# Attention and FFN layer on eight cores: weights loaded by heads of the first stage, a third score slot in some stages, last FFN in two token halves

**Trace summary.** The page is one execution under the profiler, slowest core; times in us unless marked ns, Lnnn a source line. Parts: engine busy times, 40 slices in busy tenths (PEclk is TensorE's granted clock), DMA queues, the critical chain, the costliest instruction groups (busy, mean ns, idle before and its releaser), DMA issues.

```text
span 1921.8 us, 45323 instructions; the slowest of 8 cores (1911.6 to 1921.8 us)
## 1 busy us (share of the span) xinstructions
PE 1662.2 (86%) x15492; PEld 844.1 (44%) x15762; DVE 788.8 (41%) x1638; ACT 1296.5 (67%) x1729; POOL 488.6 (25%) x661
## 2 busy tenths in 40 slices
PE   2369999999899999999899999999898999987854
PEld 1134445444444445445444445445444445444421
DVE  3143434343374434344264534354255524431224
ACT  0126687787846688778845688778855678787951
POOL 1112413122142413113132423113123322213101
PEclk9689999999999999999999999999999999999977
DMA  8744544243174836154064725343245734331123
GB/s 168 124 85 112 122 121 107 49 134 78 38 173 92 170 86 143 41 124 102 21 163 97 182 62 167 54 117 93 38 125 119 165 78 137 77 89 45 19 67 105
DMA packets 331757, 196.53 MB, mean 102 GB/s; under 512 B 288975, under 2 KB 305359, under 8 KB 331024
## 3 DMA queue, kind: packets, MB, share of 16 engines
q1 hardware_dynamic: 326656, 184.64, 40.7%
q0 software_dynamic: 4080, 8.92, 2.9%
q10 hardware_dynamic: 800, 0.05, 0.0%
HBM read 85.00 MB, written 33.55 MB: 62 GB/s over the span
## 4 chain that ended last, share of the span: by engine, by line
PE 62%; issue 12%; ACT 9%; DVE 8%; DMA 3%; SPq 3%; POOL 2%; another core or an unknown queue 0%; DVEq 0%; ACTq 0%; POOLq 0%
PE psS L492 25%; PE psS L524 13%; PE psF L492 12%; PE psO L548 11%; ACT s_probs L726 7%; DVE s_xln L677 3%; DMA s_xr<-x 2%; ACT s_ct L739 2%; DVE s_st L663 2%; DVE s_xr L691 1%; SPq L473 1%; DVE s_combn L652 1%; DMA s_xlnT<-s_xln 1%; POOL s_xr L789 1%; PE psS L587 1%
## 5 line engine op out<-in xcount | busy, mean ns | idle before, releaser
L726 ACT ACTIVATE s_probs<-psS 128x1024 bf16<-128x1024 f32 (+2 forms) x1280 | 1071.4, 894 | 460.4 <-PE psS L524 456.1
L783 POOL TENSOR_TENSOR s_probs<-s_probs,s_tril 128x256 bf16<-128x256 bf16 x512 | 334.6, 674 | 1293.8 <-ACT s_probs L726 1293.7
L548 PEld LDWEIGHTS psO<-s_v,s_probs 128*128 128x128 bf16 x8704 | 348.9, 98 | 210.4 <-issue 78.0
L548 PE MATMUL psO<-s_v,s_probs 128*128 128x65 bf16 x8704 | 372.6, 194 | 44.2 <-DVE s_combn L652 22.5
L524 PE MATMUL psS<-s_q,s_k 64*128 64x512 bf16 (+3 forms) x1280 | 375.7, 352 | 39.2 <-ACT s_probs L726 21.1
L524 PE MATMUL psS<-s_qx,s_k 64*128 64x512 bf16 (+3 forms) x1280 | 375.7, 352 | 30.1 <-ACT s_probs L726 29.1
L492 PE MATMUL psS<-s_xlnT,s_wqk 128*128 128x512 bf16 x1163 | 304.8, 383 | 10.7 <-issue 6.8
L492 PE MATMUL psF<-s_xlnT,s_wqk 128*128 128x512 bf16 x754 | 202.2, 389 | 51.8 <-DMA s_xlnT<-s_xln 45.7
L492 PE MATMUL psS<-s_wv,s_xlnT 128*128 128x512 bf16 x810 | 206.4, 381 | 6.9 <-issue 6.3
L647 DVE RECIPROCAL s_rc<-psO 128x4 f32<-128x4 f32 x256 | 45.6, 178 | 338.9 <-PE psO L548 337.6
L492 PEld LDWEIGHTS psS<-s_xlnT,s_wqk 128*128 128x128 bf16 x1248 | 107.8, 98 | 163.0 <-issue 61.5
(11 more groups left out here) (63 smaller groups left out, 962.7 us busy)
## 6 DMA issues: line engine op xcount, KB each, us to landing
s_xr<-x SPq DMA_DIRECT2D x66, 512.0 KB, 5.8
out<-s_xr SPq DMA_DIRECT2D x64, 512.0 KB, 3.5
s_xl<-x SPq DMA_DIRECT2D x62, 512.0 KB, 4.9
s_qx<-s_q SPq DMA_DIRECT2D x256, 64.0 KB, 2.0
s_k<-s_kst SPq DMA_DIRECT2D x512, 32.0 KB, 1.9
s_wqk<-wqk_p POOLq DMA_DIRECT2D x8, 512.0 KB, 18.1
s_wv<-wv_r POOLq DMA_DIRECT2D x2, 1024.0 KB, 19.9
s_ow<-ow_r POOLq DMA_DIRECT2D x2, 1024.0 KB, 39.4
```

Of the source, the lines that this page charges most:

```text
L548: mm = e.matmul(psO[:, t * 65:(t + 1) * 65], P[:, o:o + 128], s_v[:, (kt * NH + h) * 65:(kt * NH + h + 1) * 65], start=first and j == 0 an ...
L726: e.activation(s_probs[(a % 2) * 2 + j][:, c0:c1], psS[:, o + c0:o + c1], AF.Exp, bias=0.0, scale=0.125).then_inc(expd, 1)
L783: e.tensor_tensor(dg, dg, tri, ALU.mult).then_inc(masked, 1)
```

**Timings so far.**

| quantity | value |
|---|---|
| median of three runs (lowest, highest) | 1924.74 us (1920.87, 1927.96) |
| profiled execution: its own time, span of its slowest core | 1923.33 us, 1921.8 us |
| spans of the eight cores | 1911.6 to 1921.8 us |
| busy share of the span: TensorE, ScalarE, VectorE, GpSimd | 86%, 67%, 41%, 25% |
| TensorE busy in 0 to 25, 25 to 50, 50 to 75, 75 to 100 us | 0.00, 12.65, 7.05, 15.21 us |
| DMA share in the same stretches | 0.85, 0.92, 1.03, 0.44 |
| TensorE busy in 200 to 300 and 400 to 500 us | 94.45, 90.28 us |
| TensorE busy in 1880 to 1900 and 1900 to 1922 us | 9.45, 8.24 us |

**Reference program.**

```python
def attn(x):                       # x: 32 x 2048 x 1024, f32
    qkv = (x @ attn_w.T + attn_b).reshape(b, n, 16, 192).transpose(0, 2, 1, 3)
    q, k, v = split(qkv, 3, axis=-1)
    scores = einsum('bhki,bhqi->bhkq', k, q) / sqrt(64)
    probs = softmax(where(key <= query, scores, -10000.0), axis=2)
    out = einsum('bhkq,bhkl->bhql', probs, v).transpose(0, 2, 1, 3).reshape(b, n, 1024)
    return out @ out_w.T + out_b

def ffn(x):
    s = einsum('btd,dm->btm', x, Win) + bin_
    h = relu(s[..., None] * W1 + b1)
    g = einsum('btmh,mh->btm', h, W2) + b2
    return einsum('btm,md->btd', g, Wout) + bout

x = x + attn(layernorm(x))
x = x + ffn(layernorm(x))
```

**Patch.** Weights: only the first Q/K block is loaded ahead, once the third token tile is in; the first half of V follows after the transposes, in two parts, the next two Q/K blocks after the keys and queries of head pair 0 are in place, and the rest one piece at a time after the masks of the heads of stage 0. Each head pair has its own semaphore for the swaps of queries and keys. In stage 0 the V chains of stage 1 come ahead of its Q/K chains, and the Q/K chains of pair 4 ahead of the V chains of heads 8 to 15. In stages of group 3 a third score slot is made of chain banks 1 and 2, chains get bank 0 alone, and at most one chain or short product ends in a round; the output projection and FFN of the last stage have all three banks. The FFN of the last stage runs in two passes of 256 tokens. An exponential is run once at the start on ScalarE (left out of the diff below, with the relaxed width of the chain's output).

```diff
@@ -60,12 +60,12 @@
         C[min(n, len(C) - 1)][5].extend(side)
 
     if i == 0:
-        for u in (1, 2, 3):
+        for u in (1, 2, 3, 4):
             for k in range(2):
                 chain("QK", 0, u, k)
         for t in range(4):
             chain("V", 0, t, 1)
-        for u in (4, 5, 6, 7):
+        for u in (5, 6, 7):
             for k in range(2):
                 chain("QK", 0, u, k)
         lead = len(C)
@@ -82,22 +82,32 @@
         for t in range(4):
             for r in range(2):
                 chain("OP", epi, t, r)
+    if i == 0:
+        for t in range(4):
+            chain("V", nx, t, 0)
     if has_n:
         for u in range(3):
             for k in range(2):
                 chain("QK", nx, u, k)
-    if has_n:
+    if has_n and has_e:
         for t in range(2):
             chain("V", nx, t, 0)
     sc = len(C)
-    if has_e:
+    if i == nst:
+        for g in range(2):
+            chain("SC", epi, g)
+            chain("FC", epi, g)
+            for t in (2 * g, 2 * g + 1):
+                for r in range(2):
+                    H.append(("WO", epi, t, r, len(C), []))
+    elif has_e:
         chain("SC", epi)
     if has_n:
-        for t in range(2, 4):
+        for t in range(2 if has_e else 4, 4):
             chain("V", nx, t, 0)
         for k in range(2):
             chain("QK", nx, 3, k)
-    if has_e:
+    if has_e and i < nst:
         chain("FC", epi)
         for t in range(4):
             for r in range(2):
@@ -135,6 +145,15 @@
             for h in range(2):
                 after(max(lead - 1, 0) + 2 * t + h if has_n else 0, ("XB", epi, t, h))
             after(op0 + 2 * t + 1, ("LS", epi, 1, t))
+    if i == nst:
+        for t in (1, 3):
+            after(op0 + 2 * t + 1, ("LR", epi, 1, t // 2))
+            for q in (t - 1, t):
+                after(op0 + 2 * t + 1, ("LN", epi, 1, q), ("T2", epi, q, 0))
+        for g in range(2):
+            for j in range(8):
+                after(sc + 2 * g, ("RE", epi, j, g))
+    elif has_e:
         after(op0 + 5, ("LR", epi, 1, 0))
         after(op0 + 6, ("LN", epi, 1, 0), ("T2", epi, 0, 0), ("LN", epi, 1, 1), ("T2", epi, 1, 0))
         after(min(op0 + 9, sc - 1), ("LR", epi, 1, 1))
@@ -146,7 +165,7 @@
 
 PART = 2
 MM_US = 0.216
-SLOTS = (2, 2, 2, 2)
+SLOTS = (2, 2, 2, 3)
 EVEN = (1, 1, 0.5, 0.5)
 
 
@@ -310,7 +329,7 @@
         s_xln = [[sb(f"s_xln{i}{k}", [128, 1024], BF16) for k in range(2)] for i in range(2)]
         s_combn = [sb(f"s_combn{k}", [128, 512], BF16) for k in range(2)]
         s_g = sb("s_g", [65, 512], BF16)
-        s_s = s_xln[1][1][:, :].bitcast(F32)
+        s_s = [s_xln[1][1][:, :].bitcast(F32) for _ in range(nst - 1)] + [s_xln[0][1][:, :].bitcast(F32)]
         s_ob = sb("s_ob", [128, 1024], BF16)
         s_tril = sb("s_tril", [128, 128], BF16)
         s_bqk = sb("s_bqk", [128, 16], F32)
@@ -353,6 +373,8 @@
                     slot_used[k], slot_exp[k] = 2 * pos + j, 2 * s.a + j + 1
             elif s.kind in PSF_KINDS:
                 key = s[:4]
+                if s.kind in ("OP", "SC", "FC", "WO") and s.i == nst - 1:
+                    third = False
                 if s.c0 == 0:
                     f = min([b for b in range(1 if third else 3) if b not in open_], key=lambda b: ended[b])
                     bank[key], nth[key] = f, used[f]
@@ -388,8 +410,8 @@
         xt_in = [sem(f"xlnT_from{k}") for k in range(2)]
         x2t_in = [sem(f"x2lnT_from{k}") for k in range(2)]
         ct_in = [sem(f"ct_from{k}") for k in range(2)]
-        q_in = [sem(f"q_from{k}") for k in range(2)]
-        k_in = [sem(f"k_from{k}") for k in range(2)]
+        q_in = [sem(f"q{u}_in") for u in range(NP)]
+        k_in = [sem(f"k{u}_in") for u in range(NP)]
         consts, init = sem("consts_in"), sem("init_done")
         ld_xl = [sem(f"xl{t}_in") for t in range(2)]
         ld_xr = [sem(f"xr{t}_in") for t in range(4)]
@@ -399,6 +421,18 @@
         ld_ow = [sem(f"ow{r}_in") for r in range(2)]
         ld_ffn, ld_row = sem("ffn_in"), sem("bias_rows_in")
         blk = st.enter_context(nc.Block())
+
+        def passes(i):
+
+            return 2 if i == nst - 1 else 1
+
+        def pass_tokens(i, g):
+            n = QB // passes(i)
+            return slice(g * n, (g + 1) * n)
+
+        def relus(i, g):
+
+            return 8 * (i + g + 1)
 
         def tok0(i):
             return divmod(i, NG)[0], divmod(i, NG)[1] * QB
@@ -471,11 +505,11 @@
                         for hd in range(2):
                             for par in range(2):
                                 e.dma_start(dst[64 * par:64 * par + 64, :, hd, :],
-                                            src[64 * hd:64 * hd + 64, :, par, :]).then_inc(k_in[u % 2], 16)
+                                            src[64 * hd:64 * hd + 64, :, par, :]).then_inc(k_in[u], 16)
                     else:
                         c = slice(u * QB, (u + 1) * QB)
-                        e.dma_start(s_qx[0:64, c], s_q[64:128, c]).then_inc(q_in[u % 2], 16)
-                        e.dma_start(s_qx[64:128, c], s_q[0:64, c]).then_inc(q_in[u % 2], 16)
+                        e.dma_start(s_qx[0:64, c], s_q[64:128, c]).then_inc(q_in[u], 16)
+                        e.dma_start(s_qx[64:128, c], s_q[0:64, c]).then_inc(q_in[u], 16)
                 elif s.kind == "WO" and s.b == 1:
                     out_of_psum(w, ("WO", i, t, 0))
                     out_of_psum(w, ("WO", i, t, 1))
@@ -507,8 +542,8 @@
                 if s.kind == "S":
                     _, h, k0, _, diag = rounds[a]
                     u, hd = divmod(h, 2)
-                    w.wait_ge(q_in[u % 2], 32 * (4 * i + u // 2 + 1))
-                    w.wait_ge(k_in[u % 2], 64 * (4 * i + u // 2 + 1))
+                    w.wait_ge(q_in[u], 32 * (i + 1))
+                    w.wait_ge(k_in[u], 64 * (i + 1))
                     for j in range(2):
                         if after_exp[a, j]:
                             w.wait_ge(expd, after_exp[a, j])
@@ -560,7 +595,7 @@
                           lambda c: s_xlnT[:, c * QB:(c + 1) * QB])
                 elif s.kind == "V":
                     if i == 0 and s.c0 == 0:
-                        w.wait_ge(ld_wv[b], 16)
+                        w.wait_ge(ld_wv[b], 32)
                     w.wait_ge(xt_in[a % 2], 32 * i + 16 * (a // 2 + 1))
                     chain(s, f, lambda c: s_xlnT[:, c * QB + a * 128:c * QB + (a + 1) * 128],
                           lambda c: s_wv[:, b * 4096 + c * 512:b * 4096 + (c + 1) * 512])
@@ -572,22 +607,20 @@
                           lambda c: s_ow[:, b * 4096 + c * 512:b * 4096 + (c + 1) * 512])
                 elif s.kind == "SC":
                     for k in range(2):
-                        w.wait_ge(x2t_in[k], 32 * (i + 1))
+                        w.wait_ge(x2t_in[k], 32 * i + (32 if passes(i) == 1 else 16 * (a + 1)))
                     w.wait_ge(ld_ffn, 48)
-                    ct = s_ct[i % 2]
-                    chain(s, f, lambda c: s_win[:, c * 128:(c + 1) * 128],
-                          lambda c: ct[:, c * QB:(c + 1) * QB])
+                    ct = s_ct[i % 2][:, :].rearrange("p (c t) -> p c t", c=8)[:, :, pass_tokens(i, a)]
+                    chain(s, f, lambda c: s_win[:, c * 128:(c + 1) * 128], lambda c: ct[:, c, :])
                 elif s.kind == "FC":
-                    w.wait_ge(relud, 8 * (i + 1))
-                    ct = s_ct[i % 2]
-                    chain(s, f, lambda c: s_fmat[:, c * 64:(c + 1) * 64],
-                          lambda c: ct[:, c * QB:(c + 1) * QB], rows=64)
+                    w.wait_ge(relud, relus(i, a))
+                    ct = s_ct[i % 2][:, :].rearrange("p (c t) -> p c t", c=8)[:, :, pass_tokens(i, a)]
+                    chain(s, f, lambda c: s_fmat[:, c * 64:(c + 1) * 64], lambda c: ct[:, c, :], rows=64)
                 elif s.kind == "WO":
-                    out_of_psum(w, ("FC", i, 0, 0))
+                    out_of_psum(w, ("FC", i, a * passes(i) // 4, 0))
                     e.matmul(psF[f], s_g[0:65, a * 128:(a + 1) * 128], s_wout[0:65, b * 512:(b + 1) * 512],
                              start=True, stop=True, skip_group_check=True).then_inc(full[f], 1)
                 elif s.kind == "BR":
-                    w.wait_ge(ld_ow[a], 16)
+                    w.wait_ge(ld_ow[a], 32)
                     w.wait_ge(ld_row, 32)
                     w.wait_ge(init, 1)
                     for c in range(s.c0, s.c1):
@@ -606,8 +639,8 @@
             act = on_act(s)
             if s.kind == "QK":
                 dst = s_kst[a % 2][:, :] if b else s_q[:, a * QB:(a + 1) * QB]
-                if b and 4 * i + a // 2:
-                    w.wait_ge(k_in[a % 2], 64 * (4 * i + a // 2))
+                if b and (i or a >= 2):
+                    w.wait_ge(k_in[(a - 2) % NP], 64 * (i if a < 2 else i + 1))
                 bias = s_bqk[:, a + 8 * b:a + 8 * b + 1]
                 w.wait_ge(consts, 16 * 6)
```

(74 more changed lines are left out.)

**Predicted.** The prediction took TensorE to bound the middle, DMA engines the start, waits for exponentials to cost group 3 stages, and a serial chain the tail: 1924.7 - 31 - 10 - 5 = 1879 us, range 1858 to 1903.

**Outcome.** Run time went down by 1.6%.

The changed kernel takes 1892.89 us (median; 1891.60 to 1896.55) against 1926.35 us (1920.87 to 1928.11) for the kernel before: ratio 0.9841, 95% interval 0.9822 to 0.9860, so 1.6% faster (the two medians alone give 0.983, inside the interval). The profiled execution's slowest core spans 1895.0 us.

A forecast was written before the change was run, and what follows sets the result against it.

The forecast's parts named there:

- -31 us for the start: Start of the run, bounded by DMA engines: sooner tokens and removed TensorE waits, less V-weight and late-weight costs, sum to -31 us.
- -10 us for the third slot: Group 3 stages: a third slot lets ScalarE run ahead, saving a third of 28 us of exponential waits.
- -5 us for the two passes: Tail: halves of the last FFN overlap with the LayerNorm of the other tokens, -5 us.
- 8.5 us off the wait for the first tokens: Start: without 1.5 MB of weights sharing the DMA engines, the first tokens land some 8.5 us sooner.
- all 32.4 us off the waits for keys and mask: Start: pacing weights by heads takes away TensorE's waits for head 0's swapped keys (17.1 us) and a mask (15.3 us).
- some 4 us off the wait for the next stage's transposed tokens: Start: V chains first, one tile at a time, save about 4 of the 14.7 us wait.
- 14 us for V weights and late weights: Start, added: about 6 us for 1 MB of V weights after the transposes, 8 us for projections awaiting paced weights.
- The slower outcome that the prediction priced: Group 3 stages: every chain waits out its one bank's eviction, 100 us less 36 of gains, 1989 us; slower's chance 0.04.

**Why the prediction was right in direction and range, and 14 us too hopeful.**

The main cause of the gain is the start: with the weights' pacing and the new order of stage 0 alone (two score slots, one FFN pass), the kernel took 1900.28 us against 1922.70 us, a ratio of 0.9882, and the whole change brought 0.9841. Two things of the kernel before are gone. The DMAs that put the first keys in place took 17.2 us from issue to landing beside the mass of the weights, and take 4.0 us now (issues, KB each, median us to landing; kernel before from 35 to 61 us, changed kernel from 49 to 61 us):

```profile
s_k<-s_kst SPq DMA_DIRECT2D x4, 32.0 KB, 17.2
...
s_k<-s_kst SPq DMA_DIRECT2D x4, 32.0 KB, 4.0
```

And the first masks of the kernel before stood on GpSimd behind its weight loads (its timeline: start, us, what):

```profile
81.17 0.88 POOL L766 DMA_DIRECT2D s_fmat<-fmat  x1 [26.86 <-issue]
...
83.67 2.54 POOL L783 TENSOR_TENSOR s_probs<-s_probs,s_tril 128x256 bf16<-128x256 bf16 x4
```

The forecast was 1879 us, from terms of -31 us for the start, -10 us for the third slot and -5 us for the two passes; 1892.89 us was measured. All three terms had the right sign, but each was too large.

**The waits at the start.** The forecast took 8.5 us off the wait for the first tokens, all 32.4 us off the waits for keys and mask and some 4 us off the wait for the next stage's transposed tokens, and added 14 us for V weights and late weights. TensorE's waits in stage 0, in us, mean of the eight cores (in brackets the profiled core, the only one that the forecast read):

| what TensorE waits for | before | after | change | forecast |
|---|---|---|---|---|
| first transposed tokens | 30.5 (31.1) | 25.2 (24.0) | -5.4 | -8.5 |
| swapped keys, then the mask | 17.2 + 13.6 (17.1 + 15.3) | 6.8 + 0 (6.4 + 0) | -24.0 | -32.4 |
| next stage's transposed tokens | 15.2 (14.7) | 8.2 (7.2) | -7.0 | -4 |
| weights | 0 | 11.1 (9.6) | +11.1 | +14 |
| sum of these waits | 76.5 (78.2) | 51.2 (47.2) | -25.3 | -30.9 |
| TensorE's busy time | 100.6 (98.6) | 102.6 (102.5) | +2.0 | none |
| end of stage 0 | 178.5 (179.1) | 155.2 (152.0) | -23.3 | |

On the profiled core the waits fell by 31.0 us, as forecast. That is luck: this core gained the most of the eight, and terms that were too large and too small cancel.

**The step that failed: 32.4 us of waits counted as gone, and waits taken for time.** The mask's wait went with one piece of weights per head. The key wait did not: it came back at the second head pair, 6.8 us, since behind the last projection of a pair its swap still needs SyncE's issues and some 4 us of DMA. So 24.0 us were won there. TensorE's busy time then rose by 2.0 us, for the same matmuls. Most of that is the clock: it was busy at a granted clock of 0.50 for 14.7 us before and 17.8 us after (mean of the cores), and since the work goes about half as fast there, some 1.6 us of the 2.0 are explained (an estimate from these two numbers). After the 6.4 us wait for keys the clock of the profiled core stood at 0.50 of the 2.4 GHz, that is at 1.2 GHz, and a chain of eight matmuls took 3.54 us; at 1.00 it takes 1.89 us (timeline of the changed kernel; then windows: length, TensorE's busy us, then the others, granted clock, DMA share, GB/s):

```profile
60.44 3.54 PE L527 MATMUL psF<-s_xlnT,s_wqk 128*128 128x512 bf16 x8
...
68.11 1.89 PE L527 MATMUL psF<-s_xlnT,s_wqk 128*128 128x512 bf16 x8
```

```profile
60.80:63.30 2.50, 2.50 (x7) 0.91 (x6) 0.71 (x1) 0.00 (x0) 0.82 (x2) 0.50 0.43 31
63.30:70.00 6.70, 6.65 (x40) 3.07 (x40) 2.86 (x5) 1.30 (x2) 1.83 (x3) 0.97 0.66 129
134.60:139.00 4.40, 4.35 (x31) 2.11 (x31) 2.27 (x6) 2.55 (x4) 1.29 (x2) 1.00 0.83 136
```

A few long waits became more short ones. The rows show work at half clock behind one of them; how its cost is shared among the waits was not measured.

**What the parts of the start bring.** With the V chains of stage 1 put back behind its Q/K chains, stage 0 ended 7.0 us later, at 162.2 us, and the wait for the next stage's transposed tokens was back at 14.4 us; so 7.0 of the 23.3 us are the order of these chains. The other 16.3 us belong to the pacing of the weights, the semaphores for each head pair, the place of one pair's chains and the exponential run ahead; they were not separated. The exponential is the least likely of them: the 1.28 us table load that it brings forward began at 11.44 us in the kernel before, when the last tokens, which landed at 22.3 us, were still on their way.

**What stage 1 gave back.** It became 4.7 us longer, which the forecast did not have, so that of the forecast's 31 us 18.6 us are left at the end of stage 1 (mean of the cores). SyncE issues six DMAs for each Q/K pair, 3.7 us by the timeline (2.59 + 0.55 + 0.60). With the V chains ahead, the Q/K chains of stage 1 run one behind another and SyncE falls behind: on the profiled core a token load that could start at 147.8 us is issued at 156.9 us, VectorE waits 8.5 us for it between two heads, and TensorE waits for VectorE (6.3 us in stage 1, 0.8 us before). With two loads moved to ScalarE's queue, stage 1 took 97.0 us, as before the change, on all cores 96.8 to 97.8 us. With the V chains put back behind, stage 1 also took 97.0 us. The Trainium skill, page "DMA: Bandwidth & Descriptors", section "Issuing engines are not separate DMA queues", says that issuing from several engines saves only the sequencer's time to initiate, usually small beside the DMA. The trace agrees that this is what was saved, but here it was not small: a queue of 0.6 us issues delayed a 4.2 us load by 9.2 us.

**The third slot.** The forecast was -10 us, a third of 28 us of waits for exponentials; with the slot undone the kernel took 1899.38 us, so it is worth 6.5 us by the medians and 5.6 us by the mean span. (The 28 us came from windows that cut both stages short; over whole stages the waits are 7.1 and 13.6 us, 35 us in all.) In the last stage, where TensorE has least other work, that wait fell from 13.6 to 0.6 us and the stage from 145.0 to 137.4 us; the waits for masks on GpSimd rose by 3.3 us there on the profiled core. In the stages with a next one, TensorE is the bound: its wait for exponentials fell by 4.5 us over stages 3 and 4, waits for the single chain bank took its place (all waits there: 19.2 us before, 18.9 us after), 2.2 us of leftover chains moved into the next stage, and the pair became 0.4 us shorter. At the end, the slot costs 2.4 us more after the last head (57.0 us, 54.6 us without it), in line with output products that now come 1.53 us apart through one bank. The slower outcome that the prediction priced, 100 us of evictions waited out, did not come: 3.2 us of such waits were seen for output products in stages 3 and 4.

**The last FFN in two passes.** The forecast was -5 us by overlap; with one pass put back the kernel took 1893.57 us, 0.7 us more, and the part after the last head was 0.9 us longer. The step that failed is the overlap itself. TensorE takes matmuls in the order of the program: the second score chain (the product with Win) stood behind the first pass's summing chain (the product that sums the widened channels) and four output products, started at 1879.4 us, and ScalarE idled 7.66 us between the relus of the two halves. With both score chains placed ahead, the gap was 2.04 us, the end 6.1 us shorter, and the kernel took 1887.85 us. The end was then 7.0 us shorter than with one pass (50.9 and 57.9 us). So the 5 us were there, and the order forfeited them. Halving also has a price on ScalarE that the forecast left out: the relus of one half take 4.04 us, 8.08 us for both, where the kernel before needed 5.74 us:

```profile
1902.50 5.74 ACT L739 ACTIVATE s_ct<-s_xln,s_b,s_w 128x512 bf16<-128x512 f32 x8 [10.57 <-DVE s_xln L697]
```

The Trainium skill, page "PSUM — Partial Sum Buffer", section "Engine vs sequencer instructions", says that matmuls start and complete in program order; the trace agrees, with the 7.66 us as its price here.

The terms as measured, from undoing the parts: about 22 us for the start alone, 6 us for the slot and 1 us for the passes, beside 33.5 us in the medians for all; they need not add up exactly, since the slot and the passes meet in the same end and the medians of different sets of runs differ by some us (the kernel before took 1926.35 us in one set, 1922.70 us in another).

**What to carry to other kernels.**

When a wait goes, look at what its engine and its queue do next: a shorter wait for the next piece of data, work at the lower clock behind a stop, and an issuing queue that now gets its requests in one run. A split into halves overlaps only if the in-order engine's program alternates the halves at the right place; find the gap on the other engine (here ScalarE's 7.66 us) before counting the gain. An extra buffer for a wait pays where the waiting engine has nothing else to do; where it is the bound, the wait returns under another name.

**What was not expected of the hardware.**

That issuing alone can bound a stretch: a DMA from SyncE takes about 0.6 us to issue, and some forty of them, transposes and loads among them, stood one behind another from 127 to 160 us, with each transfer itself short (a swap of keys landed 2.4 us after its issue, in the median from 120 to 165 us). Two loads out of their way were worth 4.9 us of a stage. GpSimd's queue showed something like it in the kernel before: the load of s_fmat was issued only after 26.9 us without any wait that the profile names, and the first mask stood behind it; what held this issue up is not shown.
